# One register unit for all sixteen heads, and plain logits of four units ahead of the class rows, in the maxima of a two-class softmax

## The diff under test

The four register units become one, for all sixteen heads: the registers' queries of head 4g + j are copied to columns of a zeroed buffer `qx` so that its product adds rows 32j + 5g and on, and sixteen products accumulate in one bank. Its class row comes from a constant `reg_class` of 128 columns. This unit is number 0, the sixteen heads are units 1 to 16. The first four units have four banks and their plain logits (the 96 rows of parts) computed before the class rows are known, where there were three; later units share three banks. The constant part of the class rows is computed before the values are ready. Fillers ahead of the class rows are two, not four; of the thirteen between the units before the second `send_max`, twelve are left, none between the first four units. The registers' maxima are turned into rows once, for all groups, by `send_register_max`. Here "mx_reg", "mx_quad" and "mxs_reg" are their buffers; constants on GpSimd are built ahead.

```diff
-    WIN = 32
-    UNITS = GH + 1
+    QX = P + REG
+    ROW_UNITS = GH + 2
+    UNITS = FH + 1
...
-        S1_BANKS = (0, 1, BP)
+        S1_BANKS = (1, 0, BP, BM)
+        def s1_bank(v):
+            return S1_BANKS[v] if v < 4 else S1_BANKS[(v - 4) % 3]
...
+        reg_class = sb("reg_class", [ROW_MAX, P], BF16)
...
+        qx = sb("qx", [ROW_CLASS, NG * QX], BF16)
...
             pool.wait_ge(stack_in, 16 * NLOAD)
+            window = qx[:, :].rearrange("p (g x) -> p g x", g=NG)[:, :, 0:P].rearrange(
+                "p g (j c) -> p g j c", j=GH)[:, :, :, 0:REG]
+            nc.gpsimd.tensor_copy(window, q_st[0:ROW_CLASS, :, 0:REG].rearrange("p (g j) r -> p g j r", j=GH))
             nc.gpsimd.tensor_copy(q_st[0:ROW_CLASS, :, S:NQ], q_st[0:ROW_CLASS, :, 0:REG]).then_inc(qx_ready, 1)
+            pool.wait_ge(max_ready, 1)
+            nc.gpsimd.tensor_tensor(mx_quad[:, :], quad[:, :], mx_reg[:, :].to_broadcast([P, GH]),
+                                    ALU.mult).then_inc(max_step, 1)
+            pool.wait_ge(max_step, 1)
+            nc.gpsimd.tensor_copy(mxs_reg[:, 0, :], mx_quad[:, :]).then_inc(max_step, 1)
+            pool.wait_ge(max_step, 2)
+            nc.gpsimd.tensor_tensor(mxs_reg[:, 1, :], mx_quad[:, :], mxs_reg[:, 0, :],
+                                    ALU.subtract).then_inc(mxs_ready, 1)
             for g in range(NG - 1):
-                pool.wait_ge(max_ready, g * UNITS + 1)
-                nc.gpsimd.tensor_tensor(mx[:, g, T * GH:(T + 1) * GH], quad[:, :],
-                                        mx[:, g, (T + 1) * GH:(T + 1) * GH + 1].to_broadcast([P, GH]),
-                                        ALU.mult).then_inc(max_step, 1)
-                pool.wait_ge(max_step, 2 * g + 1)
-                pool.wait_ge(max_ready, (g + 1) * UNITS)
-                by = mx[:, g, 0:(T + 1) * GH].rearrange("p (t h) -> p t h", t=T + 1)
+                pool.wait_ge(max_ready, 1 + (g + 1) * GH)
+                by = mx[:, g, :].rearrange("p (t h) -> p t h", t=T)
                 nc.gpsimd.tensor_copy(mxs[:, g, :, 0, :], by).then_inc(max_step, 1)
-                pool.wait_ge(max_step, 2 * g + 2)
+                pool.wait_ge(max_step, 3 + g)
                 nc.gpsimd.tensor_tensor(mxs[:, g, :, 1, :], by, mxs[:, g, :, 0, :], ALU.subtract).then_inc(mxs_ready, 1)
...
+            def minus_reg_max():
+                act.wait_ge(mxt_tr, 1)
+                nc.scalar.activation(mrow[:, :, S:NQ],
+                                     ps[0:2 * GH, BM, S:S + NG * REG].rearrange("p (g r) -> p g r", g=NG), ACT.Copy,
+                                     scale=-1.0).then_inc(mrow_ready, 1)
             def minus_max(g):
-                act.wait_ge(mxt_tr, g + 1)
-                nc.scalar.activation(mrow[:, g, :], ps[0:2 * GH, BM, 0:NQ], ACT.Copy,
+                act.wait_ge(mxt_tr, g + 2)
+                nc.scalar.activation(mrow[:, g, 0:S], ps[0:2 * GH, BM, 0:S], ACT.Copy,
...
-            for v in range(NG * UNITS):
-                g, i = unit(v)
+            for v in range(UNITS):
                 dve.wait_ge(s1_mm, v + 1)
-                bank = S1_BANKS[v % len(S1_BANKS)]
-                if i < GH:
+                bank = s1_bank(v)
+                if v == 0:
+                    nc.vector.tensor_reduce(mx_reg[:, :], ps[:, bank, 0:S], axis=AX.X, op=ALU.max).then_inc(max_ready, 1)
+                else:
+                    g, i = divmod(v - 1, GH)
                     nc.vector.tensor_reduce(mx[:, g, i:T * GH:GH], ps[:, bank, :].rearrange("p (t q) -> p t q", t=T),
                                             axis=AX.X, op=ALU.max).then_inc(max_ready, 1)
-                else:
-                    nc.vector.tensor_reduce(mx[:, g, (T + 1) * GH:(T + 1) * GH + 1], ps[:, bank, 0:S], axis=AX.X,
-                                            op=ALU.max).then_inc(max_ready, 1)
-                if v == (NG - 1) * UNITS + 1:
-                    dve.wait_ge(max_ready, v)
-                    nc.vector.tensor_tensor(mx[:, g, T * GH:(T + 1) * GH], quad[:, :],
-                                            mx[:, g, (T + 1) * GH:(T + 1) * GH + 1].to_broadcast([P, GH]),
-                                            ALU.mult).then_inc(last_max_step, 1)
-            dve.wait_ge(max_ready, NG * UNITS)
+            dve.wait_ge(max_ready, UNITS)
+            by = mx[:, NG - 1, :].rearrange("p (t h) -> p t h", t=T)
+            nc.vector.tensor_copy(mxs[:, NG - 1, :, 0, :], by).then_inc(last_max_step, 1)
             dve.wait_ge(last_max_step, 1)
-            by = mx[:, NG - 1, 0:(T + 1) * GH].rearrange("p (t h) -> p t h", t=T + 1)
-            nc.vector.tensor_copy(mxs[:, NG - 1, :, 0, :], by).then_inc(last_max_step, 1)
-            dve.wait_ge(last_max_step, 2)
             nc.vector.tensor_tensor(mxs[:, NG - 1, :, 1, :], by, mxs[:, NG - 1, :, 0, :],
-                                    ALU.subtract).then_inc(last_max_step, 3)
+                                    ALU.subtract).then_inc(last_max_step, 1)
...
-            WARM_SUM, WARM_CLASS, WARM_PUT, WARM_MAX = 1, 4, 2, 1
+            WARM_CLASS, WARM_PUT, WARM_MAX = 2, 2, 1
...
             def logits_of_parts(v):
-                bank = S1_BANKS[v % len(S1_BANKS)]
-                _, h = unit(v)
-                if h < GH:
+                bank = s1_bank(v)
+                if v:
                     for t in range(T):
-                        mm(ps[:, bank, t * S:(t + 1) * S], q_st[0:ROW_CLASS, h, t * P:(t + 1) * P],
-                           k_st[0:ROW_CLASS, h, :], start=(t == 0), stop=False)
+                        mm(ps[:, bank, t * S:(t + 1) * S], q_st[0:ROW_CLASS, v - 1, t * P:(t + 1) * P],
+                           k_st[0:ROW_CLASS, v - 1, :], start=(t == 0), stop=False)
                 else:
-                    for j in range(GH):
-                        mm(ps[QP * j:QP * (j + 1), bank, 0:S], q_st[0:ROW_CLASS, j, NQ - WIN:NQ],
-                           k_st[0:ROW_CLASS, j, :], start=True, stop=False)
+                    for g in range(NG):
+                        for j in range(GH):
+                            at = g * QX + j * QP - g * REG
+                            mm(ps[QP * j:QP * (j + 1), bank, 0:S], qx[:, at:at + QP], k_st[0:ROW_CLASS, GH * g + j, :],
+                               start=(g == 0), stop=False)
             def logits_by_query(v):
-                g, i = unit(v)
-                bank = S1_BANKS[v % len(S1_BANKS)]
-                if v >= len(S1_BANKS):
-                    pe.wait_ge(max_ready, v - len(S1_BANKS) + 1)
-                if g == 0:
-                    if v >= len(S1_BANKS):
+                bank = s1_bank(v)
+                if v >= 4:
+                    pe.wait_ge(max_ready, v - 3 if v < 7 else v - 2)
+                if v == 0:
+                    pe.wait_ge(class_put, 2)
+                    ins = mm(ps[:, bank, 0:S], reg_class[ROW_CLASS:ROW_MAX, :], k_st[ROW_CLASS:ROW_MAX, 0, :],
+                             start=False, stop=True)
+                elif v < ROW_UNITS:
+                    if v >= 4:
                         logits_of_parts(v)
-                    if v == 0:
-                        pe.wait_ge(class_put, 2)
-                    if i < GH:
-                        for t in range(T):
-                            ins = mm(ps[:, bank, t * S:(t + 1) * S], q_st[ROW_CLASS:ROW_MAX, 0, t * P:(t + 1) * P],
-                                     k_st[ROW_CLASS:ROW_MAX, 0, :], start=False, stop=(t == T - 1))
-                    else:
-                        for j in range(GH):
-                            ins = mm(ps[QP * j:QP * (j + 1), bank, 0:S], q_st[ROW_CLASS:ROW_MAX, 0, NQ - WIN:NQ],
-                                     k_st[ROW_CLASS:ROW_MAX, 0, :], start=False, stop=True)
-                elif i < GH:
-                    h = g * GH + i
                     for t in range(T):
-                        ins = mm(ps[:, bank, t * S:(t + 1) * S], q_st[0:ROW_MAX, h, t * P:(t + 1) * P],
-                                 k_st[0:ROW_MAX, h, :], start=True, stop=True)
+                        ins = mm(ps[:, bank, t * S:(t + 1) * S], q_st[ROW_CLASS:ROW_MAX, 0, t * P:(t + 1) * P],
+                                 k_st[ROW_CLASS:ROW_MAX, 0, :], start=False, stop=(t == T - 1))
                 else:
-                    if g == 1:
+                    if v == ROW_UNITS:
                         pe.wait_ge(class_in, 32)
-                    for j in range(GH):
-                        ins = mm(ps[QP * j:QP * (j + 1), bank, 0:S], q_st[0:ROW_MAX, g * GH + j, NQ - WIN:NQ],
-                                 k_st[0:ROW_MAX, g * GH + j, :], start=True, stop=True)
+                    for t in range(T):
+                        ins = mm(ps[:, bank, t * S:(t + 1) * S], q_st[0:ROW_MAX, v - 1, t * P:(t + 1) * P],
+                                 k_st[0:ROW_MAX, v - 1, :], start=True, stop=True)
                 ins.then_inc(s1_mm, 1)
+            def send_register_max():
+                pe.wait_ge(mxs_ready, 1)
```

(89 more changed lines are left out.)

## The program it belongs to

```python
h = tok_ref(x)                                  # embeddings (8, 256, 128) @ (128, 256)
h = h + attn_ref(layernorm(h))                  # linear attention, 32 heads of 8
h = h + ffn_ref(layernorm(h))

def ffn_ref(x):                                 # H = 16 heads of D = 16, REG = 5, 256 tokens of each batch
    q, k, v = split(x @ W_qkv)
    sim = (unit(q_g) * unit(q[:, REG:])).sum(-1).mean(-1)
    sim = (sim - sim.min()) / (sim.max() - sim.min())      # over all batches
    pos = sim > 0.9
    logits = einsum('bqhd,bkhd->bhqk', q * D ** -0.5, k)
    def masked_attn(tok_mask):                  # the REG register keys are always in
        key_mask = concat([ones(REG), tok_mask])
        a = softmax(where(key_mask, logits, -inf))
        return einsum('bhqk,bkhd->bqhd', a, v)
    x_pos, x_neg = masked_attn(pos), masked_attn(~pos)
    reg_out = (x_pos[:, :REG] + x_neg[:, :REG]) * 0.5
    tok_out = where(pos, x_pos[:, REG:], x_neg[:, REG:])
    return concat([reg_out, tok_out]) @ W_proj + b_proj
```

## Baseline

| what | us |
|---|---|
| median of three runs | 118.97 (118.71 to 119.28) |
| the profiled execution | 119.56 |
| its span on the slowest core, 6 | 117.8 |
| spans of the eight cores | 115.0 to 117.8 |
| granted clock, core 6; the other seven | 0.979; 0.990 to 1.000 |
| busy: PE, DVE, ACT, POOL | 107.6, 84.9, 58.9, 40.5 |
| chain that ended last, by engine | PE 64%, DVE 26% |
| chain on core 3: four head reductions in a row | 2.49 |
| chain on core 3: one register reduction | 0.33 |
| first exp starts, core 6 | 98.89 |

### One profiled run, no edit

The page is one execution under the profiler, slowest core; times in us unless marked ns, Lnnn a source line. Parts: engine busy times, 40 slices in busy tenths (PEclk is TensorE's granted clock), DMA queues, the critical chain, the costliest instruction groups (busy, mean ns, idle before and its releaser), DMA issues.

```text
span 117.8 us, 2582 instructions; the slowest of 8 cores (115.0 to 117.8 us)
## 1 busy us (share of the span) xinstructions
PE 107.6 (91%) x949; PEld 81.2 (69%) x951; DVE 84.9 (72%) x287; ACT 58.9 (50%) x125; POOL 40.5 (34%) x66
## 2 busy tenths in 40 slices
PE   4999989869999789999899999899799999999971
PEld 1475767748998678989898999796653345434640
DVE  4436834377829999999569798989847679927852
ACT  3123063176327858798098576722641015897210
POOL 2787760048800893457161752300000201100000
PEclk9999999999999999999999999999999679999997
DMA  2793887001110001006104343000000000000002
GB/s 50 177 276 99 131 198 241 0 3 31 36 28 0 0 3 53 0 22 135 26 22 110 96 96 83 1 0 0 0 6 6 4 0 3 7 1 0 0 3 89
DMA packets 7432, 6.00 MB, mean 51 GB/s; under 512 B 1023, under 2 KB 6908, under 8 KB 7420
## 3 DMA queue, kind: packets, MB, share of 16 engines
q1 hardware_dynamic: 6634, 4.66, 16.1%
q0 software_dynamic: 512, 1.05, 3.9%
q10 hardware_dynamic: 274, 0.13, 0.4%
HBM read 3.94 MB, written 0.26 MB: 36 GB/s over the span
## 4 chain that ended last, share of the span: by engine, by line
PE 64%; DVE 26%; issue 4%; ACT 3%; POOLq 0%; POOL 0%; DVEq 0%
PE ps L1133 7%; PE ps L1237 6%; PE ps L1169 5%; PE ps L1161 5%; PE ps L1204 4%; PE ps L1457 4%; DVE mx L1049 3%; PE ps L1446 3%; PE ps L1176 3%; PE ps L1301 3%; DVE var_terms L790 2%; PE ps L1332 2%; PE ps L1480 2%; PE ps L1212 2%; PE ps L1466 2%
## 5 line engine op out<-in xcount | busy, mean ns | idle before, releaser
L339 POOL DMA_INDIRECT emb<-in_embeddings,ids x16 | 15.6, 973 | 5.0 <-issue 2.6
L383 POOL TENSOR_TENSOR gq_part<-gq_part,gq_bias 128x544 f32<-128x544 f32 x6 | 8.3, 1386 | 16.7 <-ACT gq_part L515 16.6
L1133 PE MATMUL ps<-warm 128*128 128x512 bf16 x29 | 11.9, 481 | 1.7 <-DVE warm L681 1.5
L522 ACT ACTIVATE kv<-ps,rs 128x512 f32<-128x512 f32 x16 | 10.4, 682 | 3.1 <-PE ps L1169 2.8
L1049 DVE TENSOR_REDUCE mx<-ps 128x2 f32<-128x512 f32 x16 | 10.4, 686 | 1.7 <-PE ps L1419 1.1
L659 ACT ACTIVATE ex<-ps 128x522 f32<-128x522 f32 x16 | 9.0, 603 | 1.8 <-PE ps L1446 1.7
L1204 PE MATMUL ps<-vk,q_t 128*128 128x144 f32 x64 | 9.2, 286 | 0.0
L1204 PEld LDWEIGHTS ps<-vk,q_t 128*128 128x128 f32 x64 | 8.4, 190 | 0.1
L1169 PE MATMUL ps<-qkv_emb_hi,emb_t_hi 128*128 128x512 f32 x16 | 7.0, 435 | 0.0
L501 ACT ACTIVATE gq_sq<-gq 128x512 f32<-128x512 f32 x7 | 4.4, 626 | 5.1 <-DVE gq L783 5.0
L1161 PE MATMUL ps<-gq_gram_hi,emb_t_hi 128*128 128x400 f32 (+1 forms) x16 | 5.4, 339 | 1.3 <-DVE emb_t_lo L738 1.0
(11 more groups left out here) (272 smaller groups left out, 304.7 us busy)
## 6 DMA issues: line engine op xcount, KB each, us to landing
aqkv<-in_attn_qkv_t SPq DMA_DIRECT2D x3, 256.0 KB, 5.2
q_st<-qk_parts SPq DMA_DIRECT2D x12, 64.0 KB
k_st<-qk_parts SPq DMA_DIRECT2D x12, 64.0 KB
fkv<-in_ffn_qkv SPq DMA_DIRECT2D x1, 512.0 KB, 6.6
aproj_b<-in_attn_proj_bias SPq DMA_DIRECT2D x1, 257.0 KB, 7.1
fq<-in_ffn_qkv SPq DMA_DIRECT2D x1, 256.0 KB, 6.9
emb<-in_embeddings,ids POOLq DMA_INDIRECT x16, 3.4
aproj_t<-in_attn_proj_t SPq DMA_DIRECT2D x1, 256.0 KB, 5.1
```

The source lines that it names most:

```text
L339: nc.gpsimd.indirect_dma_start(out=emb[:, n, :], out_offset=None, in_=embeddings, in_offset=bass.IndirectOffsetOnAxis(ap=ids[:, n:n + 1].b ...
L383: nc.gpsimd.tensor_tensor(gq_part[:, b % 3, :, :], gq_part[:, b % 3, :, :], gq_bias[:, :].unsqueeze(1).to_broadcast([P, T, GW]), ALU.add). ...
L522: nc.scalar.activation(kv[:, t, :, :, 0:QP].rearrange("p k j c -> p (k j) c"), ps[:, BK + t, :].rearrange("p (k c) -> p k c", c=QP), ACT.R ...
L1133: mm(ps[:, bank, :], warm[:, 0:P], warm[:, :], start=True, stop=True)
```

## A guess before measuring

The prediction took VectorE's maxima to set the pace where the change acts, with a TensorE-bound stretch after. Its terms, 1.0 + 0.6 - 0.3 + 0.6 = 1.9 us gained, gave 117.1 us, range 116.0 to 118.6.

## Measured

Faster: a run takes 1.5% less time than it did.

The changed kernel took 117.52 us (median of four runs, from 116.98), beside 119.08 us (median of four, 118.71 to 119.28) for the kernel before: a ratio of 0.985, with a 95% interval of 0.982 to 0.987. The profiled execution took 116.98 us, its slowest core (4) a span of 115.2 us, the others 113.5 to 115.1 us.

A forecast was written before the change was run, and what follows sets the result against it.

The forecast's parts named there:

- first term: Register reductions on VectorE: three of four go, about 0.33 us each in a row, two ahead of the first exp; 1.0 us.
- The class path: Transposes of the classes on TensorE: with two fillers and a plain unit moved behind them, they start sooner; 0.6 us.
- an overrun of the register products: Register unit on TensorE: its sixteen small products may outlast the idle wait for the values; 0.3 us taken off.
- The step that failed: VectorE sets the pace: Logit maxima: VectorE's reductions bound the changed stretch, TensorE only has to stay ahead; three register reductions less give 1.0 us.
- Keeping VectorE fed: First units: four with plain logits done and no filler between remove some four VectorE idles of 0.17 us; 0.6 us.
- The pass-on to the end: After the maxima: first exp moves by about the whole gain, and the TensorE-bound stretch passes it on to the end.
- The lower clock: Fewer fillers bring the lower clock earlier or on more cores; TensorE paces the reductions, about 120.0 us; slower got 0.08.

## Looking back

### Why the prediction was right in the sum and wrong in its first term

Forecast were 117.1 us and a gain of 1.9 us; measured were 117.52 us against 119.08, a gain of 1.56, and 1.94 us in the stretch that the change touches (32.81 to 30.87 us from the last mixing products to the last sum, median of eight cores). The main cause of the measured outcome is TensorE's sequence, in two places: the products that turn the classes into rows no longer wait behind fillers (with this part alone the stretch ended 0.66 us sooner), and from the class rows to the sixth head TensorE has less to do, fewer turns between products of two rows and full ones, and a fourth free bank. VectorE got its sixth head 3.78 us behind its first reduction (on one core 87.94 to 91.72) where it had been 4.71 us (89.39 to 94.10). Behind that point VectorE sets the pace and has two register reductions of 0.33 us less. With 0.93 and 0.66 us the last reduction came 1.6 us sooner, counted from the first one, which itself came 0.72 us sooner; 0.39 us of this sum of 2.33 was lost again by the end.

- **The class path** was forecast at 0.6 us less 0.3 for an overrun of the register products. The 0.3 did not come: the sixteen products took 0.62 us inside the wait for the values, and the classes themselves were ready 0.09 us sooner. Freed of the fillers, the transposes of the classes came 0.61 us closer to them, as forecast. With two fillers less, the constant products moved ahead and one plain unit moved behind the fillers, and nothing else changed, the kernel before ended the stretch 0.66 us sooner, ratio 0.993 (0.988 to 0.998). Right mechanism, with 0.3 us taken off for nothing and 0.09 not counted: 0.70 us where 0.3 was forecast.
- **The step that failed: VectorE sets the pace, and three register reductions less are worth 1.0 us.** With three of the four register reductions of the kernel before cut from 256 to 8 columns the end moved by 0.08 us, since TensorE stood at nearly the same place; with their products cut on TensorE too (one of 8 columns in place of four of 256), by 0.23; with two fillers behind them left out as well, by 0.39. Three reductions put back into the changed kernel made the last maximum 0.61 us later and the end 0.41 us. The forecast took VectorE's row of busy records for the pace and did not add up TensorE's: product pair and filler took 0.64 us for each of the first heads and 0.86 for those whose plain logits were not ready, against 0.62 of a reduction; and from one register unit to the next TensorE took 2.62 us, VectorE 2.82 with the register reduction and 2.49 without. With TensorE relieved up to the sixth head, VectorE's relief behind it did count: from there to the end of the last reduction it took 6.73 us instead of 7.39.
- **Keeping VectorE fed** was forecast at 0.6 us, for four gaps of 0.17. VectorE's gaps before the heads fell only from 0.6 to 0.4 us. With the same number of fillers put one by one between the first six units, as before the change, the stretch took 0.65 us more; with three banks and three units of plain logits ahead of the class rows instead of four, 0.60 more. The size was about right for either, and the reason was another: not the gaps, but TensorE's sequence. The fillers one by one made six more turns between products of two rows and full ones, 0.1 us each. The fourth bank saved 0.22 us of products behind the class rows, two turns, and a wait for a free bank of about 0.15 us (an estimate from the starts of the products).
- **The pass-on to the end** was forecast whole. The last reduction came 2.33 us sooner, the first exp 1.54, the end 1.94. In the changed kernel the way from the classes to the first exp is TensorE's products alone, on one core from 86.72 to 95.25 us without a gap; with three reductions put back on VectorE the first exp did not move (14.53 against 14.51 us). Why 0.39 us were lost between the last reduction and the end stays open.
- **The lower clock** on more cores, the forecast's way to 120.0 us, did not show in this stretch of the profiled run: the eight cores took 30.84 to 30.90 us for it. In the kernel before it had cost the slowest core 1.44 us (34.25 against 32.81). Two variants of the changed kernel, with the fillers one by one and with three banks, had it on two and on three cores and took 120.5 and 120.2 us; one run of each does not show why.

That the sum came so near is in part luck: the class path brought 0.4 us more than forecast, and 0.39 us less than forecast was passed on to the end.

The undone parts do not add up to one sum (0.66, 0.39, 0.65 and 0.60 are over 1.94); that this is because they share TensorE's sequence is argued, and how much of the filler order and the fourth bank would be left if both were undone was not measured. The class path was measured in ten runs and the reductions put back in four; each other part rests on one run of eight cores and is read in the stretch, not in the kernel's time. The difference between 1.94 us in the stretch and 1.56 us in the medians of the slowest core is put down to the scatter of the cores' arrival, and this is argued, not shown.

### What to carry to other kernels

Where two engines hand units to each other at nearly the same pace, add up the sequence of each, fillers and changes of product shape included, before pricing work taken off one; relief of one alone may bring a tenth of its length (here 0.08 us for 0.75). Put fillers next to products of their own shape, in pairs, and not between products of few rows: six fillers placed one by one cost 0.65 us here. Fillers ahead of a value that others wait for cost in full as soon as they outlast it (0.61 us here).

### What the runs showed of the hardware

A turn between products of two rows and products of 96 to 128 rows costs TensorE 0.1 us each time and shows as a wait of 0.21 to 0.23 us of the weight load put down to "issue"; between shapes of 98 and 128 rows no such wait is seen (a filler between two heads takes 0.22 us there). The same 0.1 us shows without two-row products: a filler behind the register products of the kernel before (98 rows, weights of 32 columns) takes 0.32 us, and so does a head's pair behind the products that turn the maxima into rows (weights of 8 columns), against 0.22.

The granted clock fell to half on single cores of some profiled runs, in this very stretch, although TensorE had little or no idle time there: on the core shown here it was busy 1.00 of each us from 89 to 92 us, and 0.87 of the one ahead. Core 2 of the changed kernel with the fillers one by one (busy us of the engines, granted clock, DMA share, GB/s):

```profile
91.00:92.00 1.00, 1.00 (x7) 0.32 (x5) 0.97 (x2) 0.00 (x0) 0.00 (x0) 1.00 0.11 15
92.00:93.00 1.00, 1.00 (x6) 0.34 (x5) 0.69 (x1) 0.00 (x0) 0.10 (x1) 0.68 0.02 3
93.00:94.00 1.00, 1.00 (x5) 0.28 (x4) 0.64 (x1) 0.00 (x0) 0.29 (x2) 0.50 0.00 0
...
98.00:99.00 1.00, 1.00 (x5) 0.52 (x4) 0.84 (x2) 0.00 (x0) 0.00 (x0) 0.50 0.00 0
```

There 0.50 is the level of 1.2 of 2.4 GHz. It cost this core 2.95 us against its neighbours, and core 6 of the kernel before 1.44 us. One such core was seen in the kernel before, one with its register reductions short, two in the changed kernel with the fillers one by one, three in the one with three banks, none in the other six kernels profiled; eight cores once each are too few to tie this to what the kernels do. Mean granted clocks of 0.978 to 0.985 on one or two cores also stand in six of the ten runs with the class part alone and in none of the three runs of the changed kernel near 117.5 us.
